# A block that ends without GpSimd's closing drain: linear attention gated by routed experts, one Trainium2 core

**Trace summary.** One profiled execution on the slowest core, in us unless ns is written; L12 is line 12 of the kernel. 1 busy time (PEld: TensorE's weight loads), 2 busy tenths in 40 slices (PEclk: granted clock), 3 DMA queues, 4 the chain that ended last, 5 costly groups with the idle time before them and its releaser, 6 DMA issues.

```text
span 251.2 us, 4843 instructions
## 1 busy us (share of the span) xinstructions
PE 223.5 (89%) x1321; PEld 169.6 (68%) x1321; DVE 199.5 (79%) x476; ACT 95.4 (38%) x283; POOL 147.5 (59%) x150
## 2 busy tenths in 40 slices
PE   5959999999369999999999989999999999999950
PEld 5828575658359999999999974555555555555530
DVE  5487673597858999976578877999998999999970
ACT  2233746689755654454454321111111111111210
POOL 3015175777500365654578888988877888886130
PEclk9995968999859999999999999999999999999995
DMA  7894011123735767777785400650001000001101
GB/s 203 208 297 140 1 53 43 54 64 111 203 86 175 242 191 206 212 213 197 206 216 158 117 21 28 199 145 21 22 24 31 21 21 24 21 22 33 29 26 42
DMA packets 29818, 27.17 MB, mean 108 GB/s; under 512 B 3736, under 2 KB 22611, under 8 KB 29792
## 3 DMA queue, kind: packets, MB, share of 16 engines
q1 hardware_dynamic: 26848, 22.37, 32.2%
q0 software_dynamic: 2272, 4.25, 5.0%
q10 hardware_dynamic: 672, 0.23, 0.4%
HBM read 19.96 MB, written 7.34 MB: 109 GB/s over the span
## 4 chain that ended last, share of the span: by engine, by line
PE 63%; DVE 22%; POOL 6%; issue 4%; DMA 2%; ACT 1%; DVEq 0%; ACTq 0%; POOLq 0%
PE bank L661 14%; PE bank L670 13%; PE bank L624 12%; DVE m L949 8%; DVE attn L956 7%; POOL expert_rows L305 5%; PE bank L544 5%; PE bank L521 4%; PE bank L621 3%; PE bank L539 3%; PE bank L533 3%; PE bank L653 2%; DMA expert_rows<-row,pos_i 2%; PE bank L612 2%; PE bank L615 1%
## 5 line engine op out<-in xcount | busy, mean ns | idle before, releaser
L315 POOL TENSOR_TENSOR kv<-proj 128x1024 f32<-128x1024 f32 x32 | 62.3, 1953 | 12.1 <-PE bank L624 11.9
L325 POOL DMA_INDIRECT token_gates<-xT,rows x39 | 39.6, 1015 | 40.8 <-ACT xT L488 36.8
L624 PE MATMUL bank<-kv,tri 128*128 128x512 f32 x128 | 62.9, 594 | 0.0
L305 POOL DMA_INDIRECT expert_rows<-row,pos_i x32 | 31.3, 977 | 33.3 <-issue 17.9
L949 DVE TENSOR_TENSOR m<-bank,proj 128x1024 f32<-128x1024 f32 x32 | 39.1, 1220 | 6.0 <-PE bank L624 5.7
L670 PE MATMUL bank<-w_sb,hT 128*128 x312 | 41.6, 277 | 1.2 <-DVE z L979 1.0
L661 PE MATMUL bank<-xlT,w1s 128*128 128x128 f32 x312 | 41.2, 276 | 0.4 <-ACT xlT L481 0.4
L670 PEld LDWEIGHTS bank<-w_sb,hT 128*128 128x128 f32 x312 | 37.9, 192 | 2.0 <-issue 2.0
L956 DVE TENSOR_REDUCE attn<-m 128x128 f32<-128x1024 f32 x32 | 38.8, 1211 | 0.3
L970 DVE TENSOR_TENSOR hT<-bank,nb_sb 128x512 f32<-128x512 f32 x39 | 26.9, 690 | 15.1 <-PE bank L661 13.6
L661 PEld LDWEIGHTS bank<-xlT,w1s 128*128 128x128 f32 x312 | 38.0, 192 | 0.6 <-ACT xlT L481 0.6
(11 more groups left out here) (139 smaller groups left out, 316.1 us busy)
## 6 DMA issues: line engine op xcount, KB each, us to landing
w1s<-in_L_ffn_w SPq DMA_DIRECT2D x39, 256.0 KB
rows<-expert_rows SPq DMA_DIRECT2D x39, 65.5 KB, 3.0
row<-token_gates SPq DMA_DIRECT2D x8, 256.0 KB, 4.9
out_dram<-xin SPq DMA_DIRECT2D x32, 64.0 KB, 1.5
xin<-in_L_attn_x SPq DMA_DIRECT2D x2, 512.0 KB, 6.4
xin<-in_L_attn_x SPq DMA_DIRECT2D x1, 768.0 KB, 7.1
token_gates<-xT,rows POOLq DMA_INDIRECT x39, 3.2
expert_rows<-pad_rows SPq DMA_DIRECT2D x8, 65.5 KB
```

Source lines behind the costliest of these rows:

```text
L305: g.indirect_dma_start(table[:, :], bass.IndirectOffsetOnAxis(ap=pos_i[:, n:n + 1], axis=0), row[:, n, :], None).then_inc(scat_in, 16)
L315: g.tensor_tensor(kv[:, n % KB, :].rearrange("p (h e d) -> p h e d", d=DH, h=H), k3.unsqueeze(2).to_broadcast([P, H, DH, DH]), v3.unsqueez ...
L325: g.indirect_dma_start(gates[:, :], bass.IndirectOffsetOnAxis(ap=rows[:, s % RL, RID:RID + 1].bitcast(I32), axis=0), gate[:, s % RG, :], N ...
L624: return t.matmul(prefix[:, n % 2, half * BANK:(half + 1) * BANK], tri[:, :], kv[:, n % KB, half * BANK:(half + 1) * BANK], start=True, st ...
```

**Starting point.**

| what | us |
|---|---|
| median of 3 runs | 250.77 |
| lowest and highest run | 249.98, 253.85 |
| the profiled execution's own time | 253.03 |
| span of its trace | 251.2 |
| TensorE busy | 223.5 (89%) |
| VectorE busy | 199.5 (79%) |
| GpSimd busy | 147.5 (59%) |
| ScalarE busy | 95.4 (38%) |

**Task.**

```python
x = L0_attn_x                                  # (8, 512, 128)
xn = _layernorm(x, axis=-1)
s = _L0_attn_ref(xn, Wq, Wk, Wv, Wo, Wb, bb)
#   q, k l2-normalised per head (16 heads of 8); v = x @ Wv; beta = sigmoid(x @ Wb + bb)
#   scores = tril(q . k) * beta of the key;  s = (scores @ v) @ Wo
g = _silu(_L0_ffn_ref(xn, centroids, ln_g, ln_b, w1, b1, w2, b2))
#   eid = argmax(x @ centroids.T); alpha = sigmoid(x . centroids[eid])
#   out = x + alpha * (relu(xln @ w1[eid] + b1[eid]) @ w2[eid] + b2[eid])
x = x + s * g
```

**Change tried.** The block is opened with an option that leaves GpSimd's drain out at its end. The engines' programs inside the block stay the same, their waits among them. GpSimd's transfers are all waited for by SyncE inside the block, on `scat_in` and `gate_out`.

```diff
@@ -216,7 +216,7 @@
                 skip_runtime_bounds_check_because="the tables' values are counts of experts, and rows bounded by the last pad's")
             return values
 
-        block = ctx.enter_context(nc.Block())
+        block = ctx.enter_context(nc.Block(no_gpsimd_drain=True))
 
         @block.sync
         def _(sp):
```

**Forecast.** Most of the span was taken as bound by TensorE and VectorE, its end by GpSimd's drain at the exit. From the median, 250.77 - 3.1 = 247.7 us, 1.2% less, with a range of 246.4 to 250.6 us.

**After the run.** Change in run time: -1.2%.

The changed kernel takes 249.21 us (median of 20 runs) against 251.79 us for the kernel before (median of 20 runs). The ratio is 0.9884, with a 95% interval of 0.9856 to 0.9911: 1.2% faster, about 2.9 us (2.2 to 3.6 us by the interval). The profiled execution took 247.39 us, and its span is 245.6 us.

The account below looks back on a forecast made before the run.

Parts of the forecast that it names:

- the end is set by the last engine at the exit: Block's exit: all engines meet there; GpSimd arrives last, its closing DRAIN ending near 250.9 us, 5.9 us behind its compute.
- 3.1 us of the drain's row of 6.7 us would come back: Block's exit: without the DRAIN the end moves from 251.15 to about 248.05 us, saving about 3.1 us.
- the last store covers the rest: Output path at the exit: SyncE waits 1.2 us for its store and becomes last to arrive, at about 247.85 us.
- the drain's work might be met later, behind the span: Program's end outside the profiled span: the DRAIN's work is met there, time stays about 250.8 us; chance one in six.
- nothing ahead of the exit changes: Everything before 244 us: claimed unchanged, as the change acts only on what follows the last useful instruction.

**Why the prediction was right.**

The main cause: all engines meet at the end of the block, and GpSimd was the last to arrive, since its closing drain ended 5.9 us behind its last addition. With the drain gone, SyncE and its last store are the last to arrive, and SyncE's idle time at the exit falls from 3.3 to 0.2 us. The time fell to 0.9884 of before (0.9856 to 0.9911), and a drain put back by hand as GpSimd's last instruction brought it back to 0.998 (0.9937 to 1.0022).

- That the end is set by the last engine at the exit was right. When GpSimd was let off its last four additions with the drain kept, the drain still took 5.9 us behind its last work, but ended 1.8 us ahead of SyncE's branch, and the time was 0.9853 of before (0.9808 to 0.9897).
- That 3.1 us of the drain's row of 6.7 us would come back was right: the last store covers the rest. The prediction took 1.2% off the time, and 1.2% was measured. In us it said 247.7 and 249.21 were measured: it took 3.1 us from the median of three runs, 250.77 us, while over 20 runs the kernel before has a median of 251.79 us. From that, 3.1 us less would have been 248.7 us. The size is known no better than the interval, 2.2 to 3.6 us.
- That the drain's work might be met later, behind the span, was given one chance in six and did not happen. An execution's own time was 253.03 - 251.2 = 1.8 us above its span before, and 247.39 - 245.6 = 1.8 us after; over the runs of the changed kernel the difference stays at 1.7 to 1.8 us.
- The prediction did not ask what the drain's 5.9 us are, and the theory taken into the experiments, that any GpSimd drain costs about 6 us, was wrong. With three more drains in the program, one ahead of all indirect transfers cost nothing, one behind 39 transfers cost 3.3 us, and the closing one, with none issued since, cost nothing; SyncE's idle time at the exit was 0.2 us, and the time fell to 0.9864 of before (0.9821 to 0.9908), as if the closing drain had been left out. The 5.9 us behind 71 transfers and the 3.3 us behind 39 are both about 0.08 us per transfer, paid though the last of them had landed long before.
- That nothing ahead of the exit changes holds for the code, and was not shown for the times. The two profiled executions also differ by 2.7 us ahead of the exit. The gain does not need this part: executions of the changed kernel alone spread over 3.5 us, and two kernels without the option, their closing drain kept but short or hidden, reach ratios of 0.985 and 0.986. But in the three profiled kernels with the option the first stage's last scatter started 1.4 to 2.4 us earlier than in the three without, and why stays open.

The Trainium skill, page "VectorE: DVE Perf Modes", section "The DRAIN you can't avoid", names two kinds of drain: the flush of VectorE's pipeline after each of its operations, and drains of about 12 ns on all engines from the preamble and postamble around a program. Neither gives the price of GpSimd's closing drain: at the end of this block SyncE's drain took 7 ns and VectorE's 0.33 us, and GpSimd's ended 5.9 us behind its last work, so the measurement decides.

**What to carry to other kernels.**

Look at the last microseconds of a trace for the engine on which the others wait at the exit, and credit a change there only down to the next engine's arrival: here 3.1 us of a row of 6.7 us. Here every transfer that GpSimd issued was already waited for by semaphore, so leaving its closing drain out took no wait away that the data needed. Two ways that keep the drain brought the same gain within the intervals: earlier drains in stretches where GpSimd has slack (three of them, 0.9864 of the time before), and a GpSimd program that ends earlier (0.9853).

**What was not expected of the hardware.**

A GpSimd drain has no fixed price. It cost about 0 us with no indirect transfer since the last drain (twice), 3.3 us behind 39 and 5.9 us behind 71, about 0.08 us for each transfer, although all of them had landed; behind 32, the last of them only just issued, it cost 3.75 us. The number of rows written fits less well (it would give 2.9 us in place of 3.3 us behind the 39), but each transfer is given 128 row numbers, so whether the price goes by transfers or by row numbers stays open, as does what the drain does in that time. The row of a drain starts while older work on its engine still runs (17,973 ns for one that cost 3.75 us), so its length is read only against the end of the instruction ahead of it.
